# Attention with the FFN interleaved: score pairs half a step apart, alternating accumulator banks in the first block, and an FFN table that crosses block ends

## What was changed

Scores: the loop issued both score pairs of a step one behind the other in blocks 1 to 3, and then values, sums and units. Now all blocks issue one pair, values, sums and the burst units, then the next pair, then the other units. The first block has no units, so it uses banks 6 and 7 as a second pair of accumulators: head pairs there alternate, and a pair's values no longer wait for the copy of the pair before nor leave out a step. The table counts steps through all blocks, gives 4.6 units to a step rather than 5.2, counts a transpose as 0.4 rather than 0.6, and puts 3.6 more into the second step of a head pair (no values there) and 3.6 fewer into the third (values of two steps). Both halves of an `f2` now stand in the same GELU window, over a block's end too. LayerNorm scales of a block's first row tile are made ahead of the other three (on VectorE and ScalarE; that part of the diff is cut). The matmul for the scale of W2 moves from step 48, bank 6 to step 58, bank 4.

```diff
 NY = 5
 STEPS = NP * NKT // 2
-RATE = 5.2
-TR_COST = 0.6
+RATE = 4.6
+SHIFT = 3.6
+TR_COST = 0.4
 WO_STEP = 5
 BURST = 26
+NSTEP = NQB * STEPS
 class Plan:
...
     def __init__(self):
         self.slot = {}
         self.slot_step = {}
-        self.ops = [[0] * STEPS for _ in range(NQB)]
-        self.burst = [[0] * STEPS for _ in range(NQB)]
+        self.ops = [0] * NSTEP
+        self.burst = [0] * NSTEP
         self.ln, self.gelu, self.rms = {}, {}, {}
+        self.step, self.credit, self.free = STEPS, 0.0, 0
         for fb in range(NQB):
             self.one_block(fb)
-        for hf in range(2):
-            self.new_slot("f2", NTT - 1, hf, 32, 1.0)
+        self.rows_out(NTT - 1)
+
+    def share(self, step):
+
+        return RATE + {1: SHIFT, 2: -SHIFT}.get(step % (NKT // 2), 0.0)
     def new_slot(self, kind, t, i, n, cost):
         self.slot[(kind, t, i)] = len(self.slot)
-        if self.qb < NQB:
+        if self.step < NSTEP:
             for _ in range(n):
                 if self.free > 0:
                     self.free -= 1
-                    self.burst[self.qb][self.step] += 1
+                    self.burst[self.step] += 1
                     continue
-                if self.credit <= 0:
+                while self.credit <= 0:
                     self.step += 1
-                    self.credit += RATE
-                self.ops[self.qb][self.step] += 1
+                    self.credit += self.share(self.step)
+                if self.step >= NSTEP:
+                    return
+                self.ops[self.step] += 1
                 self.credit -= cost
-            self.slot_step[(kind, t, i)] = self.qb * STEPS + self.step
+            self.slot_step[(kind, t, i)] = self.step
     def not_before(self, step):
         if self.step < step:
-            self.step, self.credit = step, RATE
+            self.step, self.credit = step, self.share(step)
+
+    def rows_out(self, t):
+        for hf in range(2):
+            self.new_slot("f2", t, hf, 32, 1.0)
     def one_block(self, fb):
-        self.qb, self.step, self.credit, self.free = fb + 1, WO_STEP, RATE, 0
+        self.not_before((fb + 1) * STEPS + WO_STEP)
         t0 = 4 * fb
         for t in range(t0, t0 + 4):
             for hf in range(2):
                 self.new_slot("wo", t, hf, 8, 1.0)
-        self.ln[fb] = self.step + 3
-        if fb:
-            self.new_slot("f2", t0 - 1, 0, 32, 1.0)
-        self.not_before(self.ln[fb] + 2)
+            if t == t0:
+                self.ln[(fb, 0)] = self.step + 2
+        self.ln[(fb, 1)] = self.step + 3
         for t in range(t0, t0 + 4):
             self.new_slot("t1", t, 0, 8, TR_COST)
             for fc in range(8):
...
             self.not_before(g)
             if t:
                 self.free = BURST
-                for hf in range(2) if t > t0 else (1,):
-                    self.new_slot("f2", t - 1, hf, 32, 1.0)
+                self.rows_out(t - 1)
             self.not_before(g + 8)
             for k in range(4):
                 self.new_slot("t2", t, k, 8, TR_COST)
-        assert self.qb == NQB or self.step < STEPS - 1, self.step
+        assert fb == NQB - 1 or self.step < (fb + 2) * STEPS, self.step
 PLAN = Plan()
...
         DK = [SM["dK0"], SM["dK1"]]
         DV = [SM["dV0"], SM["dV1"]]
         Sp = [PS[:, 0:1024], PS[:, 1024:2048]]
-        cV = bank(4)
-        cD = bank(5)
+
+        def cV(b):
+            return bank(6 if b < NP and b % 2 else 4)
+
+        def cD(b):
+            return bank(7 if b < NP and b % 2 else 5)
         SLOT = PLAN.slot
...
                 E = Et[it % NE]
                 if j == 0:
                     e.wait_ge(DV[b % 2], 16 * (b // 2 + 1))
-                    if b >= 1:
-                        e.wait_ge(SM["vEV"], b)
+                    if b >= 2:
+                        e.wait_ge(SM["vEV"], b - 1 if b <= NP else b)
+                    if b == 4:
+                        e.wait_ge(SM["vW2s"], 2)
                 e.wait_ge(SM["aEX"], it + 1)
                 for r in range(4):
-                    e.matmul(cV[32 * r:32 * r + 32, :],
+                    e.matmul(cV(b)[32 * r:32 * r + 32, :],
                              Vp[b % 2][:, j, 32 * r:32 * r + 32],
                              E[:, 512 * (r // 2):512 * (r // 2) + 512],
                              start=(j == 0), stop=(j == NKT - 1),
                              tile_position=(0, 32 * r), skip_group_check=True)
             def sums(it):
-                j = it % NKT
+                b, j = divmod(it, NKT)
                 for r in range(4):
                     E = Et[(it + r % 2) % NE]
-                    mm = e.matmul(cD[32 * r:32 * r + 32, :], ones_b[:],
+                    mm = e.matmul(cD(b)[32 * r:32 * r + 32, :], ones_b[:],
                                   E[:, 512 * (r // 2):512 * (r // 2) + 512],
                                   start=(j == 0), stop=(j == NKT - 2),
                                   tile_position=(0, 32 * r),
...
                                 if m == NP - 1:
                                     mm.then_inc(SM["pX"], 1)
                                 yield
-                    if fb:
-                        yield from ffn2(4 * fb - 1, 0)
                     for w in range(4):
                         t = 4 * fb + w
                         k = SLOT[("t1", t, 0)]
...
                                 if c == NDC - 1:
                                     mm.then_inc(SM["pX"], 1)
                                 yield
-                        if w:
-                            yield from ffn2(t - 1, 0)
                         if t:
-                            yield from ffn2(t - 1, 1)
+                            for hf in range(2):
+                                yield from ffn2(t - 1, hf)
                         for q in range(4):
                             k = SLOT[("t2", t, q)]
                             e.wait_ge(SM["vQ2"], 4 * t + q + 1)
...
                     yield
             units = side()
-            for p in range(NIT // 2):
+            score(0)
+            for p in range(NSTEP):
                 s = p % (NKT // 2)
-                qb, ls = divmod(p, STEPS)
-                if s == 2 and p >= 2:
-                    its = range(2 * p - 4, 2 * p)
-                elif s == 1 or p == 0:
+                score(2 * p + 1)
+                if p < STEPS:
+                    its = range(2 * p - 2, 2 * p) if p else range(0)
+                elif s == 1:
                     its = range(0)
                 else:
-                    its = range(2 * p - 2, 2 * p)
-                if qb == 0:
-                    if p == 0:
-                        score(0)
-                    score(2 * p + 1)
-                    for it in its:
-                        values(it)
+                    its = range(2 * p - 4 if s == 2 else 2 * p - 2, 2 * p)
+                for it in its:
+                    values(it)
+                for it in its[::2]:
+                    sums(it)
+                for _ in range(PLAN.burst[p]):
+                    next(units)
+                if 2 * p + 2 < NIT:
                     score(2 * p + 2)
-                    if ls == STEPS - 1:
-                        score(2 * p + 3)
-                    for it in its[::2]:
-                        sums(it)
-                    if ls == 48:
-                        e.wait_ge(SM["vW2s"], 1)
-                        e.matmul(bank(6)[:, 0:1], ones_f[:], w2s1[:],
-                                 start=True, stop=True, skip_group_check=True
-                                 ).then_inc(SM["pW2s"], 1)
-                else:
-                    if p > STEPS:
-                        score(2 * p)
-                        score(2 * p + 1)
-                    for it in its:
-                        values(it)
-                    for it in its[::2]:
-                        sums(it)
-                    for _ in range(PLAN.burst[qb][ls] + PLAN.ops[qb][ls]):
-                        next(units)
+                for _ in range(PLAN.ops[p]):
+                    next(units)
+                if p == 58:
+                    e.wait_ge(SM["vW2s"], 1)
+                    e.wait_ge(SM["vEV"], 3)
+                    e.matmul(bank(4)[:, 0:1], ones_f[:], w2s1[:], start=True,
+                             stop=True, skip_group_check=True
+                             ).then_inc(SM["pW2s"], 1)
             values(NIT - 2)
             values(NIT - 1)
             sums(NIT - 2)
...
```

More of the change, by code:

```diff
@@ L935, in _, with ln_chain @@
         def _(e):
-            def ln_chain(fb):
-                e.wait_ge(SM["vLN"], fb + 1)
-                e.activation(r2[:], lnmv[:, :, 1], AF.Ln, scale=1.0 + EPS,
+            def ln_chain(fb, part):
+                w = slice(1, 4) if part else slice(0, 1)
+                e.wait_ge(SM["vLN"], 2 * fb + part + 1)
+                e.activation(r2[:, w], lnmv[:, w, 1], AF.Ln, scale=1.0 + EPS,
                              bias=eps2v[:])
```

(78 more changed lines are left out.)

## The program it belongs to

```python
B, S, D, F, heads, hd = 4, 4096, 1024, 4096, 16, 64
def block(x):
    z = layernorm(x)
    q, k, v = split_heads(z @ Wq.T), split_heads(z @ Wk.T), split_heads(z @ Wv.T)
    q, k = q*cos - roll(q, 1)*sin, k*cos - roll(k, 1)*sin
    x = x + merge(softmax(q @ k.T / sqrt(hd)) @ v) @ Wo.T
    h = gelu(bitlinear(layernorm(x), w1, b1))
    return x + bitlinear(h, w2, b2)
def bitlinear(x, w, b):   # int8 rows, ternary weights
    xq = round_to_127_levels(rmsnorm(x));  wq = ternary(w)
    return xq @ wq.T + b
```

## Where the time went without the edit

| What | Value |
|---|---|
| median of three executions | 1965.3 us (1960.11 to 2081.88) |
| the profiled execution | 1959.47 us |
| its span on the slowest core | 1957.9 us |
| TensorE busy | 1606.0 us (82%) |
| ScalarE busy | 1347.6 us (69%) |
| VectorE busy | 1028.3 us (53%) |
| exponentials (L974), 1,024 of them | 1064.4 us busy; idle before them 232.7 us, 201.2 of it ended by scores (L772) |
| second stage | from about 400 us; TensorE 90% busy or nearly so from 800 to 1700 us |
| end without attention | from about 1750 us to the end |

### Its profile

How to read it: one execution, slowest core, us unless ns; L and a number is a source line. 1 busy time by engine, 2 the same in 40 slices (tenths; PEclk the granted TensorE clock), 3 DMA queues, 4 the chain that set the end, 5 groups by cost and what they waited for, 6 DMA issues and landing times.

```text
span 1957.9 us, 35025 instructions; the slowest of 8 cores (1940.6 to 1957.9 us)
## 1 busy us (share of the span) xinstructions
PE 1606.0 (82%) x12306; PEld 599.9 (31%) x12346; DVE 1028.3 (53%) x1429; ACT 1347.6 (69%) x1420; POOL 221.4 (11%) x186
## 2 busy tenths in 40 slices
PE   4578878658878887988989888988897998967787
PEld 1233334112222222333323233333332333323443
DVE  4245534268999655455345535445555455266542
ACT  2334355769989878877797877878877878852432
POOL 2233342111211000000000000000000000000000
PEclk9788989889989999999999989999998999989898
DMA  9666655886777411111141111113311111020000
GB/s 212 199 165 191 214 182 173 261 271 220 240 268 222 176 67 47 47 58 57 47 144 47 57 47 57 47 58 109 127 47 57 47 58 58 1 98 4 19 11 22
DMA packets 70070, 216.86 MB, mean 111 GB/s; under 512 B 6480, under 2 KB 33232, under 8 KB 59216
## 3 DMA queue, kind: packets, MB, share of 16 engines
q1 hardware_dynamic: 47792, 141.11, 21.4%
q0 software_dynamic: 22112, 73.51, 12.8%
HBM read 191.63 MB, written 31.46 MB: 114 GB/s over the span
## 4 chain that ended last, share of the span: by engine, by line
PE 47%; DVE 14%; DMA 9%; ACT 8%; SPq 7%; DVEq 6%; issue 6%; POOL 1%; ACTq 1%; another core or an unknown queue 0%; POOLq 0%
PE PS L849 12%; PE PS L883 9%; PE PS L786 8%; PE PS L769 8%; ACT Et L974 7%; SPq L275 4%; PE PS L796 3%; DVEq L1038 2%; DMA w1a<-w1T 2%; PE PS L820 2%; DMA h<-w2T 2%; PE PS L546 2%; DVE wgt L1039 2%; DVE hm L1108 2%; DVE q2s L1104 2%
## 5 line engine op out<-in xcount | busy, mean ns | idle before, releaser
L974 ACT ACTIVATE Et<-PS,negG 128x1024 bf16<-128x1024 f32 x1024 | 1064.4, 1134 | 232.7 <-PE PS L772 201.2
L769 PE MATMUL PS<-Qp,Kp 64*128 64x512 bf16 x1024 | 364.4, 387 | 135.2 <-ACT Et L974 117.0
L772 PE MATMUL PS<-Qp,Kp 64*128 64x512 bf16 x1024 | 372.0, 394 | 0.0
L786 PE MATMUL PS<-Et,Vp 128*32 128x512 bf16 x4096 | 324.9, 401 | 28.9 <-DVEq L1002 27.2
L849 PE MATMUL PS<-w1q,q1f 128*128 128x512 fp8e4 x1024 | 254.6, 387 | 28.1 <-DVE q1f L1154 28.1
L1160 DVE SCALAR_TENSOR_TENSOR h<-PS,c1o,b1b 128x512 f32<-128x512 f32 x128 | 95.7, 748 | 292.0 <-PE PS L849 291.1
L883 PE MATMUL PS<-w2q,q2f 128*128 128x512 fp8e4 x1024 | 240.8, 384 | 1.9 <-ACT q2f L989 1.6
L769 PEld LDWEIGHTS PS<-Qp,Kp 64*128 64x128 bf16 x1024 | 90.3, 93 | 444.6 <-issue 433.7
L796 PE MATMUL PS<-Et,ones_b 128*32 128x512 bf16 x2048 | 202.4, 396 | 0.0
L546 PE MATMUL PS<-wv_b,zT 128*128 128x512 bf16 x498 | 126.6, 396 | 33.1 <-ACT vst L455 18.4
L849 PEld LDWEIGHTS PS<-w1q,q1f 128*128 128x128 bf16 x1024 | 88.4, 99 | 179.0 <-issue 98.1
(11 more groups left out here) (126 smaller groups left out, 1552.9 us busy)
## 6 DMA issues: line engine op xcount, KB each, us to landing
Kp<-kscr SPq DMA_DIRECT2D x32, 1024.0 KB, 4.8
h<-w2T POOLq DMA_DIRECT2D x64, 512.0 KB, 5.3
Vp<-vscr SPq DMA_DIRECT2D x32, 1024.0 KB, 5.5
xs<-x_tm SPq DMA_DIRECT2D x32, 512.0 KB, 10.4
w1a<-w1T SPq DMA_DIRECT2D x16, 1024.0 KB, 14.8
h<-w1T POOLq DMA_DIRECT2D x32, 512.0 KB, 5.4
kscr<-kcs SPq DMA_DIRECT2D x64, 128.0 KB
vscr<-vst SPq DMA_DIRECT2D x64, 128.0 KB, 2.8
```

Source lines behind the costliest of these rows:

```text
L769: e.matmul(Sp[it % 2][:, 0:512], K[0:64, j * 128:(j + 1) * 128], Q[0:64, :], start=True, stop=True, tile_position=(0, 0), skip_group_check ...
L772: e.matmul(Sp[it % 2][:, 512:1024], K[64:128, j * 128:(j + 1) * 128], Q[64:128, :], start=True, stop=True, tile_position=(64, 0), skip_gro ...
L786: e.matmul(cV[32 * r:32 * r + 32, :], Vp[b % 2][:, j, 32 * r:32 * r + 32], E[:, 512 * (r // 2):512 * (r // 2) + 512], start=(j == 0), stop ...
L974: e.activation(Et[it % NE][:], Sp[it % 2], AF.Exp, bias=negG[:, m:m + 1], scale=SCALE).then_inc(SM["aEX"], 1)
```

## Measured

Change in run time: +3.0%.

The change made the kernel slower: 2020.5 us median of four executions (2016.48 to 2022.26) beside 1962.7 us before, a ratio of 1.0301 with a 95% interval of 1.0269 to 1.0333. In some executions of several of these kernels the cores of one die run at a lower granted clock and the time is some per cent longer (one of the four before, 2081.88 us); the ratios, and the times given for the experiments, leave these out, and 1962.7 us is a median with it.

A forecast was written before the change was run, and what follows sets the result against it. The prediction held that TensorE sets the pace in blocks 1 to 3, with ScalarE running dry but not full. From the profiled 1959.5 us it summed -60 -13 -3 +38 to about 1922 us, range 1886 to 1958.

The forecast's parts named there:

- The 21.6 us stays.: Blocks 1 to 3: TensorE's 21.6 us wait for the evacuated transpose before the first FFN product, 850 to 1700 us, stays unchanged.
- The forecast's own rival: Turns cost 0.2 us each, 77 us, waits move to transposes, half of 60 us returns: about 1990 us; no separate chance.
- should remove most of the wait for exponentials: TensorE before a step's first score: 46.3 us from 850 to 1700 us, about 60 us over three blocks, mostly removed.
- about 0.1 us, and 384 of them 38 us: Each step gains one more turn between scores and other products on TensorE, costing about 0.1 us; 384 add 38 us.
- takes that away: First block: second accumulator pair removes ScalarE's 12.6 us wait for sums at six head changes; booked as 13 us.
- saves perhaps 3 us: At the kernel's end, the early LayerNorm of one row tile saves perhaps 3 us, called a guess.

## Review

### Why the prediction was wrong

The forecast was 1922 us, faster by 2%; the kernel took 2020.5 us, slower by 3.0% [2.7, 3.3]. The main cause is not the half step between the scores, which the forecast weighed, but the new FFN table and the split LayerNorm that came with it: TensorE now reaches work that VectorE has not finished. With the table and the LayerNorm of before put back, half-step scores and the new banks kept, the kernel took 1973.5 us, a ratio to before of 1.0066 instead of 1.0301; on core 0, from the first exponential to the end, it lost some 15.5 us instead of 52.4. The largest single piece found is at the start of a block's FFN: with the LayerNorm unsplit and the gap of two steps behind it put back, the kernel took 1997.0 us, 1.0166.

**Step that failed first: "The 21.6 us stays."** This is the wait of TensorE ahead of the FFN's first products, until VectorE has evacuated the transposes from PSUM; the sum left it, and waits like it, at no change. They did not stay. Ahead of the FFN's first products and of its second and first transposes TensorE stood idle 26.8 us before (21.6, 3.3 and 1.9 us, from 850 to 1700 us) and 51.9 us after (26.5, 18.0 and 7.4), nearly all of it waiting for VectorE. The old table left two steps between LayerNorm and the first transposes, and put half an `f2` there; the new one splits the LayerNorm instead and leaves nothing. The timeline of block 2 of after shows what that meets (core 0; start, us, engine, line, idle before):

```profile
1070.72 0.56 PE L852 MATMUL PS<-eye_h,q1s 128*128 128x128 f16 x7
1071.67 1.20 DVE L1067 TENSOR_REDUCE mxn<-y 128x1 f32<-128x1024 f32 x1
1072.79 1.21 DVE L1068 TENSOR_REDUCE mxn<-y 128x1 f32<-128x1024 f32 x1
1074.08 0.21 DVE L1070 BATCH_NORM_AGGREGATE lnmv<-bs 128x2 f32<-128x12 f32 x1
1074.40 3.36 DVE L1018 RECIPROCAL Dn<-Dn 128x256 f32<-128x256 f32 x2
...
1077.68 0.63 DVE L1163 TENSOR_SCALAR q1f<-PS 128x1024 bf16<-128x1024 f16 x1
...
1078.57 1.01 PE L863 MATMUL PS<-w1q,q1f 128*128 128x512 fp8e4 x2 [7.28 <-DVE q1f L1163]
...
1079.52 0.61 PE L786 MATMUL PS<-Qp,Kp 64*128 64x512 bf16 x1
...
1080.28 1.12 ACT L979 ACTIVATE Et<-PS,negG 128x1024 bf16<-128x1024 f32 x1 [4.25 <-PE PS L786]
```

The transposes end at about 1071.3, but VectorE is still at the statistics of the last row tile, and then at the reciprocals of the head pair that has just ended; the evacuation of 0.63 us starts at 1077.68. TensorE, which takes its queue in order, stands 7.28 us, scores and all, and ScalarE runs dry for 4.25 us. Putting the one chain and the gap back took 9.1 us off block 2 and 10.6 off block 3 (381.2 to 372.1, 382.3 to 371.7 us), and 3.4 us off block 1 behind its first head pair: 23 of the 52 us that core 0 lost between its first exponential and its end. Split and gap were put back in one run. The gap is the likelier part: with the gap kept, blocks 2 and 3 under the old table took 376.9 and 378.5 us with the split and 376.5 and 375.5 without it.

The wait ahead of the second transposes is another matter. In block 2 it was 1.3 us before, 7.3 after, 2.6 with the old table and 11.2 with chain and gap put back under the new rates. The forecast's own rival had named it ("the waits move to the transposes, which now come more to a step"), but with turns of twice the price, and it stopped at 1990 us.

**Second failed step: the change "should remove most of the wait for exponentials", 60 us over three blocks.** With the half step alone, 5.0 of the 22.9 us of block 2 went (17.9 us stayed), not the 20 that the forecast counted per block. Adding up the idle time ahead of the scores step by step in block 2 of before, 11.8 of 22.9 us lie in steps that follow one with no FFN units. There the step takes 2.0 us at the median, two exponentials, and ScalarE sets the pace: TensorE waits wherever its scores stand. An idle time that is waiting for the engine which sets the pace is no reserve. Behind steps with units the wait was short: the second score of a step began 0.326 us after the first at the median, and 0.226 us where nothing was waited for.

**The cost of a turn was right: "about 0.1 us, and 384 of them 38 us".** A turn is a change between products of different shape: scores, values and sums, or units. A step with five units takes 0.322 + 0.442 + 0.322 + 0.322 + 1.186 = 2.594 us after, and without the wait 0.226 + 0.322 + 0.442 + 0.322 + 1.185 = 2.497 before, so 0.097 us. Block 2 had 359 such turns before and 483 after, 12 us. The step of before, with its wait, alternated between 2.48 and 2.60 us. The half step thus trades a wait of mostly 0.1 us or less for a turn of 0.1 us, and alone cost 7.8 and 6.7 us in blocks 2 and 3: some 12 us of turns paid, 5.0 us of wait returned. The Trainium skill ("TensorEngine Tiling (Array Packing)", Key Properties) says that a change of tiling mode, unlike a change of tile, drains TensorE. The trace agrees: values and sums, both 128x32, follow each other at 0.442 us for eight products, and the 0.1 us appears only between groups of different shape (scores 64x128, values and sums 128x32, units 128x128).

**The gain in block 0 was real, and was given back: "takes that away", 13 us.** The second pair of accumulators was to end ScalarE's waits for sums at head changes. They went, and block 0 fell from 289.3 to 272.5 us. The 12.6 us that the forecast counted were those from 430 us on; in all of block 0 they were 30.5 us on core 0. Not all of it came back, because at the fifth head pair the values now waited 9.9 us for VectorE to make the scale of W2. And Wo is loaded into the buffer through which W1 and W2 are streamed to be quantized, and that stream goes by VectorE: it ended 291.6 us after the first exponential before, 2.3 us behind block 0, and 299.9 us after, 27.4 us behind it. With one accumulator pair put back alone it ended at 286.9 us, so it is the second pair that makes it later; how is not settled. The forecast never asked what else had to be ready when block 0 ends sooner. Core 0 of after, when block 1 begins:

```profile
645.26 1.28 DVE L1048 SCALAR_TENSOR_TENSOR w2q<-h,thr,wgt 128x1024 fp8e4<-128x1024 f32 x1
646.62 0.38 SPq L713 DMA_DIRECT2D h<-woscr  x1
...
657.34 1.91 PE L836 MATMUL PS<-h,ctx 128*128 128x512 bf16 x4 [25.77 <-DMA h<-woscr]
...
660.24 1.11 ACT L979 ACTIVATE Et<-PS,negG 128x1024 bf16<-128x1024 f32 x1 [27.27 <-PE PS L786]
```

Five steps into block 1 TensorE reaches the first projection and stands 25.77 us (1.4 us before), with the next scores behind it. The Trainium skill ("TensorE: Matmul & The Clock Gate", The mechanism) states that matmuls start and end strictly in program order; the trace agrees, ScalarE's 27.27 us are the same wait. Two runs show the cause from both sides. With 16 of the 96 chunks left out the first head pair of block 1 took 41.8 instead of 68.7 us. With one accumulator pair, as before, block 0 and that head pair took 329.0 instead of 341.2 us (on all eight cores 325.3 to 331.7 instead of 337.0 to 343.0). So this part cost 12 us on balance on core 0.

**The end: "saves perhaps 3 us".** The early LayerNorm of one row tile was to shorten the FFN that runs alone behind the attention. That end took 8.2 us more on core 0 (214.7 to 222.9). Before, half of an `f2` stood between the last projection and the first transposes and covered the LayerNorm: the first FFN product began 41.2 us after the last exponential. After, it began at 42.5 us, with that half, 7 us, still to do. With the order and the LayerNorm of before the end took 215.4 us. With the order alone put back it took 223.3 us, and with the one LayerNorm chain and the gap alone 224.6, so neither by itself brings the end back, and what each costs is not told apart.

**What stays open.** Two cores of after were slower at the end than core 0: the slowest took 238.1 us there, at a granted clock of 0.74 in its last 120 us, beside 0.89 on core 0, and no run isolated why. Without these 15 us the slowest core of that execution would have been another, at 2011.2 us, so they are at most 9.5 us of its 2020.7. The slowdown does not rest on them: the three other executions, with a mean granted clock of 0.926 or more on every core, took 2016.5 to 2021.0 us. The rates of the table alone were no loss in blocks 2 and 3: with half-step scores and the LayerNorm of before, 372.1 and 371.7 us with the new rates beside 376.5 and 375.5 with the old table. In block 1 behind its first head pair it is the other way, and no run isolated why: 326.8 us with the new rates and 317.7 with the old table, where the kernel before took 322.8.

### What to carry to other kernels

Before idle time of an in-order engine is booked as a gain, sort it by what sets the pace in that step: waiting for the engine that is full there (here ScalarE, in the steps without units) is no reserve, and a gap in a hand-made table may be what keeps the backlog of an engine that is off the path (here VectorE) from reaching it. When a stage is made shorter, list what runs beside it and must be done at its end (here a weight stream on VectorE that frees a buffer); it becomes the next wait, and at the head of an in-order queue it holds back all that stands behind it. Count changes of shape on TensorE as a cost per step, here 0.1 us each.

### What the runs showed of the hardware

- A wait costs more than its length. Right behind TensorE's 7.28 us stand in block 2, a score matmul is recorded at 0.61 us, and at 0.39 us before it; the same follows the 25.77 us wait, where four projection products took 1.91 us, beside 1.90 us for eight a block later in the run with the gap put back (0.48 and 0.24 us each). TensorE's granted clock was 1.00 from 1060 to 1071 us, 0.53 from 1078.6 to 1083 and 1.00 again from 1083 to 1090; behind the other stand it was 0.51 from 657.3 to 663 us. So the clock had fallen from the upper of its two levels, 2.4 GHz, to the lower, 1.2 GHz, while TensorE stood.
- On the slowest core of after the granted clock of the end differed from that of core 0 for the same products (windows from 1900 us to the end; us, then busy us and instructions by engine, granted clock, DMA share, GB/s), first the slowest core, then core 0:

```profile
1900.00:2020.00 120.00, 98.77 (x426) 44.88 (x424) 39.73 (x52) 35.71 (x40) 4.03 (x4) 0.74 0.03 14
```

```profile
1900.00:2004.00 104.00, 82.87 (x420) 40.32 (x417) 38.95 (x51) 34.95 (x40) 4.03 (x4) 0.89 0.04 16
```

About the same 420 products took 16 us more there. From 1907 to 1927 us the granted clock was 0.81 on cores 6 and 7 and 1.00 on cores 4 and 5, of the same die, and on core 0; from 145 to 235 us of the same execution it was 0.81 on cores 4 and 5, and 0.94 and 0.96 on cores 6 and 7. So this share, which is neither of the two levels, held on two cores of a die at a time and not on all four.
